# A two-layer graph transformer on eight cores: the high parts of gelu's results are copied by ScalarE instead of VectorE

**Profile.** How to read it: one execution, slowest core, us unless ns; L and a number is a source line. 1 busy time by engine, 2 the same in 40 slices (tenths; PEclk the granted TensorE clock), 3 DMA queues, 4 the chain that set the end, 5 groups by cost and what they waited for, 6 DMA issues and landing times.

```text
span 425.3 us, 9699 instructions; the slowest of 8 cores (423.6 to 425.3 us)
## 1 busy us (share of the span) xinstructions
PE 398.9 (94%) x3748; PEld 346.8 (82%) x3748; DVE 363.7 (86%) x902; ACT 264.0 (62%) x553; POOL 208.6 (49%) x234
## 2 busy tenths in 40 slices
PE   8798989999999999999999899999999999999882
PEld 7668977899788986898888887898788977897771
DVE  5798984888899978998899879998899979886893
ACT  3354525796559763895479663995478654882830
POOL 3423478235763658255844558354934566261030
PEclk9999999999999999999999999999999999999997
DMA  7791823362162515172244406081335316000001
GB/s 182 172 253 61 209 68 86 90 145 79 26 151 57 156 39 135 41 172 77 67 110 99 131 22 165 12 198 52 94 84 131 93 27 149 2 25 2 2 25 33
DMA packets 29271, 39.58 MB, mean 93 GB/s; under 512 B 3816, under 2 KB 17952, under 8 KB 29088
## 3 DMA queue, kind: packets, MB, share of 16 engines
q1 hardware_dynamic: 29216, 38.88, 35.8%
HBM read 14.69 MB, written 2.10 MB: 39 GB/s over the span
## 4 chain that ended last, share of the span: by engine, by line
PE 57%; DVE 28%; ACT 4%; POOL 4%; issue 2%; DMA 2%; SPq 1%; POOLq 0%; DVEq 0%; ACTq 0%
PE pair L1308 29%; PE pair L1335 11%; DVE leaky_s L974 4%; PE pair L1359 4%; PE pair L1323 3%; PE pair L1474 3%; DVE stats L906 3%; PE pair L1428 3%; DVE mx_a L984 2%; DVE qk L990 2%; DVE pair L965 2%; PE pair L1349 2%; POOL rstd L480 2%; DVE x L921 2%; SPq L345 1%
## 5 line engine op out<-in xcount | busy, mean ns | idle before, releaser
L644 ACT ACTIVATE leaky_s<-leaky_s,low_r 128x256 f32<-128x256 f32 x124 | 61.4, 498 | 12.7 <-DVE low_r L974 11.8
L484 POOL TENSOR_TENSOR act_r_lo<-act,act_r_hi 128x512 fp32r<-128x512 f32 x32 | 44.9, 1405 | 45.2 <-DVE act_r_hi L1219 32.5
L478 POOL TENSOR_TENSOR rstd<-mv,eps 128x2 f32<-128x2 f32 x32 | 7.3, 228 | 93.8 <-DVE mv L910 93.8
L637 ACT ACTIVATE leaky_s<-pair 128x1024 f32<-128x1024 f32 x28 | 28.8, 1029 | 37.6 <-PE pair L1349 33.7
L331 POOL TENSOR_TENSOR probs<-probs,rel 128x512 f32<-128x512 f32 x28 | 33.1, 1202 | 16.5 <-DVE rel L1117 14.6
L632 ACT ACTIVATE probs<-pair 128x1024 f32<-128x1024 f32 (+1 forms) x30 | 30.2, 1010 | 16.9 <-PE pair L1359 16.5
L974 DVE CUSTOM_DVE_ANT_0 leaky_s<-pair,off_q 128x256 f32<-128x256 f32 x112 | 40.5, 417 | 0.0
L984 DVE TENSOR_REDUCE mx_a<-pair 128x4 f32<-128x1024 f32 x32 | 38.2, 1219 | 1.9 <-PE pair L1428 1.4
L965 DVE TENSOR_TENSOR pair<-pair,leaky_s 128x1024 f32<-128x1024 f32 x28 | 34.4, 1228 | 4.4 <-ACT leaky_s L637 4.3
L1359 PE MATMUL pair<-ident,leaky_s 128*128 128x128 f32 x248 | 32.3, 274 | 1.8 <-ACT v_a L632 1.5
L684 ACT ACTIVATE probs<-pair 128x1024 f32<-128x1024 f32 x32 | 31.8, 1024 | 2.7 <-PE pair L1464 2.6
(11 more groups left out here) (248 smaller groups left out, 1190.0 us busy)
## 6 DMA issues: line engine op xcount, KB each, us to landing
stack_a<-qk SPq DMA_DIRECT2D x84, 128.0 KB, 2.3
stack_r<-qk SPq DMA_DIRECT2D x84, 128.0 KB, 2.4
xt<-in_xT SPq DMA_DIRECT2D x8, 256.0 KB, 3.6
adj_a<-in_adjT SPq DMA_DIRECT2D x8, 256.0 KB, 3.4
xn<-in_x SPq DMA_DIRECT2D x8, 256.0 KB, 3.0
adj_q<-in_adj SPq DMA_DIRECT2D x8, 256.0 KB, 3.6
out<-n SPq DMA_DIRECT2D x7, 256.0 KB, 2.2
leaky_s<-in_w SPq DMA_DIRECT2D x3, 512.0 KB, 10.0
```

What stands on the lines that cost most here:

```text
L484: return nc.gpsimd.tensor_tensor(dst, src, hi, ALU.subtract)
L644: last = nc.scalar.activation(rows[:, k, t], rows[:, k, t], ACT.Exp, scale=-1.0, bias=low_r[:, p, k, t:t + 1], accum_out=den_r[:, t, k * G ...
```

**Starting point.**

- median of 3 runs: 428.64 us (428.63 to 428.99)
- profiled execution: 427.21 us, span of the slowest core 425.3 us
- spans of the eight cores: 423.6 to 425.3 us
- busy: TensorE: 398.9 us, 94% of the span
- busy: VectorE: 363.7 us, 86%
- busy: ScalarE: 264.0 us, 62%
- busy: GpSimd: 208.6 us, 49%
- chain that ended last: TensorE 57%, VectorE 28%, ScalarE 4%, GpSimd 4%

**Computes.**

```python
# layer 0
attn = softmax(q @ k.T / sqrt(32))
out = sum(((attn * (adj == r)) @ (src @ Wv[r] + bv[r])) for r in range(4))
x = ln(src + out @ Wo + bo, g1, beta1)
ff = gelu(x @ W1 + b1, approximate=False) @ W2 + b2      # 256 -> 1024 -> 256
x = ln(x + ff, g2, beta2)
# layer 1
e = q @ k.T
e = where(e >= 0, e, 0.2 * e)
h = softmax(where(adj > 0, e, -9e15)) @ v
out = ln(concat([ln(h, g1, b1), x]) @ Wffn.T, g2, b2) + x
```

**Change tried.** VectorE's four casts per graph are gone. ScalarE copies each part into `act_hi` directly behind its gelu; it waits for the gelu's own signal first. The fourth part reuses slot 0, so its copy waits for `down(0)` to have read the first part. GpSimd's subtractions and TensorE's products are as before and wait for the same signals.

```diff
@@ ScalarE
+            def act_high(c, graph):
+
+                act_e.wait_ge(act_done.sem, act_done.at(graph, c + 1))
+                copy(act_hi[:, c % SLOTS], act[:, c % SLOTS]).then_inc(act_hi_done.sem, 1)
+
@@
                     act_e.wait_ge(up_mm.sem, up_mm.at(g2, 1))
                     gelu(0, B_UP[0]).then_inc(act_done.sem, 1)
+                    act_high(0, g2)
                 if g1 is not None:
                     act_e.wait_ge(sr_mm.sem, sr_mm.at(g1))
                     low(3, B_RR[3]).then_inc(low_done.sem, 1)
                 if g2 is not None:
                     act_e.wait_ge(up_mm.sem, up_mm.at(g2, 2))
                     gelu(1, B_UP[1]).then_inc(act_done.sem, 1)
+                    act_high(1, g2)
                     if opened(g2):
                         weights(LQ, LK)
                     act_e.wait_ge(up_mm.sem, up_mm.at(g2, 3))
                     gelu(2, B_UP[2]).then_inc(act_done.sem, 1)
+                    act_high(2, g2)
                     if opened(g2):
                         weights(WF)
 
                     act_e.wait_ge(act_split.sem, act_split.at(g2, 1))
                     act_e.wait_ge(up_mm.sem, up_mm.at(g2))
                     gelu(3, B_UP[3]).then_inc(act_done.sem, 1)
+                    act_e.wait_ge(down_part.sem, down_part.at(g2, 1))
+                    act_high(3, g2)
                     if opened(g2):
                         weights(LV)
@@ VectorE
                     lowest_row(2, B_RR[2]).then_inc(low_r_done.sem, 1)
-                if g2 is not None:
-                    dve.wait_ge(act_done.sem, act_done.at(g2, 1))
-                    nc.vector.tensor_copy(act_hi[:, 0], act[:, 0]).then_inc(act_hi_done.sem, 1)
                 if g1 is not None:
                     dve.wait_ge(low_done.sem, low_done.at(g1))
                     leaky(3, B_RR[3]).then_inc(leaky_done.sem, 1)
-                if g2 is not None:
-                    dve.wait_ge(act_done.sem, act_done.at(g2, 2))
-                    nc.vector.tensor_copy(act_hi[:, 1], act[:, 1]).then_inc(act_hi_done.sem, 1)
                 if g1 is not None:
                     dve.wait_ge(leaky_done.sem, leaky_done.at(g1))
                     lowest_row(3, B_RR[3]).then_inc(low_r_done.sem, 1)
-                if g2 is not None:
-                    dve.wait_ge(act_done.sem, act_done.at(g2, 3))
-                    nc.vector.tensor_copy(act_hi[:, 2], act[:, 2]).then_inc(act_hi_done.sem, 1)
@@
                     maximum(0, row_banks(g3)[0]).then_inc(mx_a_done.sem, 1)
-                if g2 is not None:
-                    dve.wait_ge(down_part.sem, down_part.at(g2, 1))
-                    dve.wait_ge(act_done.sem, act_done.at(g2))
-                    nc.vector.tensor_copy(act_hi[:, 0], act[:, 0]).then_inc(act_hi_done.sem, 1)
```

**After the run.** The kernel takes 437.09 us (436.1 to 437.43, 4 runs) against 428.81 us before, 1.02 times as long (95% interval 1.0184 to 1.0210). The change makes it slower by 8.3 us. In a few executions the cores of one die show a lower granted clock (0.81 to 0.84 in one of 469.62 us); these are left out of the ratios, and they move no median here by more than 0.2 us.

A forecast was written before the change was run, and what follows sets the result against it. The prediction took TensorE, busy 94% of the span, to set the pace where the change acts. Seven stalls of 0.7 us sum to 4.9 us, less some tenths in the last turn: 433.2 us, range 429.8 to 435.3.

The forecast's parts named there:

- The step for the later turns: Ahead of the fourth gelu: three ScalarE copies of 0.55 us, less idle time and slack, stall TensorE's row scores by 0.7 us.
- 0.33 us in hand: Turn around 280 us: the fourth gelu ends at 282.93, the row scores start at 283.26 behind the down part.
- The step that failed: First row scores: the same TensorE stall of 0.7 us counted in each of seven turns, 4.9 us in sum.
- in two turns the row scores wait for gelu already: First row scores in two turns: they wait for gelu before the change, so the whole delay counts there.
- some tenths: Last turn: some tenths of a us taken off, as it has no such row scores and gets its last low part earlier.
- TensorE reaches them late enough: Exponentials behind the fourth copy: put off by about 1.6 us in all, which TensorE was said to reach late enough.
- VectorE's freed time: Start and end: four casts fewer, about 1.85 us per graph, little on the path; opposite case, shorter waits, 427.5 us; faster 0.08.

**Why the time came out higher than forecast.**

**The main cause is a wait that three copies on ScalarE make.** In each turn of the loop one graph passes gelu in four parts, and ScalarE now copies the first three parts ahead of the fourth gelu. TensorE's row scores, the first attention products of the next graph, wait for that gelu. In the six later turns one copy fits into ScalarE's idle time; three delay the gelu beyond what TensorE can hide, and each turn gets 0.84 us longer. That is 4.8 of the 8.3 us. Shown by taking copies away: with the first graph cast by VectorE and the later graphs copied by ScalarE in all four parts the kernel took 433.8 us, 4.8 us above the kernel before; with the second and third part of the later graphs also back on VectorE it took 429.35 us, the kernel before beside it 428.97 us. The other part is the opening turn, in which the first graph passes gelu: with only that graph copied by ScalarE the kernel took 431.6 us, 2.7 us above the kernel before.

**The step for the later turns was right in mechanism and nearly in size.** The forecast took 3 x 0.55 us of copies, less 0.64 us of idle time and 0.33 us in hand, and so a stall of 0.7 us. Measured: a copy takes 0.63 us and starts 0.03 us behind the end of its gelu; what follows it starts 0.53 us later. The fourth gelu starts 1.06 us later (1.65 - 0.64 = 1.01 was expected). In one of these turns TensorE stands still for 0.56 us and starts the row scores 0.76 us later after the first gelu, and a turn gets 0.84 us longer (5.0 us in six, where 6 x 0.7 = 4.2 was expected).

The Trainium skill, page "ScalarE: Activation LUTs", section "What ACT_TABLE_LOAD costs", gives 186 ns + 0.833 ns per element for an ACTIVATE with immediate scale and bias, so an estimate of 612 ns for 512 elements. The trace has 632 ns for each of the 32 copies. The Trainium skill, page "ScalarE: Activation LUTs", section "Table sets: the hidden batching unit", says that copy stands in every table set. The trace agrees: around the gelus and copies of the turn at 285 us the table loads start at 283.24 and 291.20 us, and there is none between.

**The step that failed is the opening turn.** The forecast counted seven equal stalls of 0.7 us, though it said itself that in two turns the row scores wait for gelu already and the whole delay counts there. It is one turn, not two: the two waits of 1.5 us in all that it read are those of the matmul (0.6 us) and of its weight load (0.8 us) in the opening turn. There ScalarE has no idle time ahead of the fourth gelu and TensorE has nothing in hand, so neither 0.64 nor 0.33 us could be taken off. The fourth gelu starts 6.17 us after the first instead of 4.14 us, 0.68 us for each of three copies where the forecast took 0.55 us, and the stall grows from 0.6 to 2.4 us. Up to the next graph's first gelu this turn is 2.6 us longer instead of 0.7 us. That is about half of the 3.9 us by which the forecast of 433.2 us was short. Another 0.8 us are in the six later turns (5.0 against 4.2 us), and most of the rest is in the end, where some tenths had been taken off and 0.7 us were added.

**What the forecast did not see: the clock falls behind that stall.** After 2.4 us without work the granted clock goes to 0.50 on seven of eight cores (1.2 GHz), on the slowest core for some 6 us, and the row scores take 2.08 us there instead of 1.21. With the stall filled by dummy products in the kernel that copies only the first graph by ScalarE, the clock stays up and the next graph starts 1.8 us earlier. This did not shorten that kernel (431.9 us, 431.6 us without the filler): the later turns took 2.3 us more, and TensorE's waits for the transfers that bring the operands of its attention scores (the stacked rows) were 1.7 us longer in the median core. So the opening's 2.7 us are shown as a whole. How they would divide into stall, clock and transfers stays open, and so does why those transfers come later once the clock stays up; that was not tried.

The Trainium skill, page "TensorE: Matmul & The Clock Gate", section "What's actually happening", states that the throttled state is the default and that activity releases it. The trace agrees: the clock falls behind the stall and is back at 0.97 and more after 6 us of dense matmuls.

**The last turn.** The forecast took off some tenths, since the last low part comes earlier there. The exponentials, ScalarE's next work behind the gelus and copies, start 1.9 us later after the first gelu (7.96 against 6.04 us in the median core), and the forecast, which had 1.6 us, said that TensorE reaches them late enough. In the last turn it does not: it waits 0.9 us for them on all eight cores and on none before the change. No gain is seen. On core 1:

```profile
390.04 1.09 PE L1356 MATMUL pair<-ident,leaky_s 128*128 128x128 f32 x8 [0.87 <-ACT leaky_s L644]
```

The stretch from the last graph's first gelu to the end is 0.7 us longer, but a kernel whose last turn was as before the change also had 0.6 us of that. Against one profiled execution before, what that wait costs cannot be told from the spread.

**VectorE's freed time bought nothing that can be seen; the forecast had expected little of it.** It was busy for 12.5 us less, and its maxima and leaky maxima waited for 14.5 us more (9.2 + 11.0 against 1.4 + 4.3 us). Where two casts in each later graph were taken from it and TensorE got no new stall, the kernel took 429.35 us against 428.97 us, the same within the noise.

**What to carry to other kernels.**

Before work is moved to an engine that is busy only 62% of the span, look at the one chain in which it would stand: its idle time there (0.64 us) and the slack of whoever waits for its end (0.33 us) decide, and one copy fitted in where three did not (two were not tried). Cost the first turn by its own rows: there the same copies met neither slack nor idle time, and the turn got 2.6 us longer instead of 0.84 us. What frees an engine that waits for others anyway, as VectorE did here, buys only longer waits.

**What the runs showed of the hardware that was not expected.**

- A stall of 2.4 us in otherwise dense work was followed by a granted clock of 0.50 on seven of eight cores in one execution, and on five of eight in one of the kernel that copies only the first graph by ScalarE. A stall of 0.6 us at the same place left it at 1.00 on all cores, and so did the long stall filled with dummy products.
- Microseconds saved early need not arrive at the end: with the long stall filled the second graph started 1.8 us earlier, and the six turns that followed took 2.3 us more, 1.7 us of it in TensorE's waits for transfers within the core. Why is open.
